# A hand-ordered three-layer attention block: the order within a step set anew, and one more wait ahead of the second layer's stack loads

## The chip, the cores and the metric

The kernel runs on one core of one Trainium2 chip. The metric is device time in microseconds of one execution; lower is better.

## What is computed

The reference is a Flamingo-like block over a batch of 32 sequences of 256 tokens of width 256, with 16 heads of 16:

```python
x = x + tanh(g_xattn[0]) * cross_attention(layernorm(x), ctx, mask)           # 120 keys, scores clipped
x = x + tanh(g_ffn[0])   * recurrent_cell(layernorm(x), ...)                  # a scan over the batch
x = x + tanh(g_xattn[1]) * cross_attention(layernorm(x), ctx, mask, group_prob)  # probabilities times group_prob
x = x + tanh(g_ffn[1])   * (self_attention(x') + top2_of_8_experts(x'))       # x' = layernorm(x)
```

## The kernel before

There are three layers: the first holds the first cross attention and the recurrent cell, the second the second cross attention, the third the self attention and the experts. Each is a loop over the batch. Each engine has its own program, written by hand, and the engines meet only through semaphores; every engine runs its instructions strictly in the order of its list. A step of a layer works on several batch elements at once (`steps`): `m` is the one whose scores are begun, `l = m - 1` the one that is finished, `n = m + 1` the one whose projections are made, `p = m + 2` the one that is loaded and normalised, `r` the recurrent cell's. The lists `first_layer`, `second_layer` and `third_layer`, one of each name per engine, say in which order these pieces stand.

For one batch element the pieces are, in order: `turn_rows` (transpose the normalised rows), `queries` and `keys` (projections; in the third layer in halves), `high` on ScalarE and `queries_low`/`keys_low` on VectorE (split each into two parts), SP's `store_parts` to DRAM and `load_stacks` back into `q_stack` and `k_stack` in another layout (two loads of 512 and 256 KB and six of 60 or 128 KB), `vals`. Then, one step later, `tops` (score products, only to find each row's maximum) and `maximum` on VectorE; `shift_half` (VectorE splits the negated maxima, TensorE transposes them), `shift_half_turned` (ScalarE copies them out of PSUM) and `move_half` (a DMA on ScalarE's queue puts 16 KB of them into four more rows of `q_stack`: the shift row). After it `second` makes the scores again, now transposed and with the shift inside, `exponential` turns them into probabilities (in the first layer VectorE's `clip` stands between, in the second VectorE's `group` follows), and `products` multiplies them with the values, two units at a time, into `o_ps`. A group of `products` is eight matmuls on 32 columns each. Half of an element's `second` and `products` fall in its own step, the rest in the next. `attended_half` copies the result to SBUF, `turn_attended_tile` transposes it, `attended` divides by the sums, and the output projection and residual follow.

The score products go through two PSUM banks in turn: a `tops` waits until the one two before it has been reduced, a `second` until the one two before it has been read. `shift_half` for the second half of the heads waits for the attended tiles, since both use one bank of `work`. The first `second` of each half waits for the shift row:

```python
if i == 0:
    pe.wait_ge(shift_moved.sem, shift_moved.at(L, m, 16 * (g + 1)))
```

POOL makes the masks, `rstd` and the recurrent cell's sums (`recur`) and issues the loads of inputs.

## Time and profile before

| | us |
|---|---|
| median of 3 runs (2797.29 to 2814.32) | 2804.13 |
| the profiled execution's own time | 2810.87 |
| its span, first to last instruction | 2809.2 |
| TensorE busy (91% of the span) | 2558.6 |
| VectorE busy (72%) | 2010.1 |
| ScalarE busy (46%) | 1301.4 |
| mean granted TensorE clock, share of full speed | 0.967 |

The first layer takes up roughly the first 980 us of the span, the second the stretch from there to about 1740, the third the rest. In the rows PE is TensorE's matmuls, PEld its weight loads, DVE VectorE, ACT ScalarE, ACTq and SPq the DMA issues of ScalarE and SP. Lines of instructions give the start and length in us, the line of the code, and in brackets the idle time before and what ended it. Nearly all matmuls have one line, that of a helper, so they are told apart by their tiles.

### The profile page before, as it was taken

To read this page: it belongs to the slowest core of one execution; us is meant where nothing else is said; L and a number is where in the kernel's file an instruction comes from. 1 tells how busy PE (TensorE), PEld (TensorE's weight loads), DVE (VectorE), ACT (ScalarE), POOL (GpSimd) and SP (SyncE) were. 2 spreads that over 40 slices of the span, in tenths; PEclk is the share of its full clock that TensorE was granted. 3 is DMA by queue.
4 is the path that set the end of the run, shared out by engine and by line. 5 is a ranking of instruction groups with operands and counts; after the bars stand their busy time and mean duration, and the time that the engine had idled before them with its cause. 6 is when DMAs were issued, how large, how long until landed. Compare 5 with 4: busy or idle time off the path is not lost.

```text
span 2809.2 us, 63179 instructions
## 1 busy us (share of the span) xinstructions
PE 2558.6 (91%) x18696; PEld 1978.1 (70%) x18696; DVE 2010.1 (72%) x4801; ACT 1301.4 (46%) x2820; POOL 1030.3 (37%) x1175
## 2 busy tenths in 40 slices
PE   2899999999999579898989995699999999999998
PEld 1688888888888456666666663577777777777775
DVE  5777777777776157777777775577777777777774
ACT  0344444444444224444444442265566556565655
POOL 2344445445443445444444441123222322222221
PEclk9899999999999789999999998799999999999998
DMA  4554544545543166666656663445544554445442
GB/s 126 126 134 122 130 125 122 134 116 128 130 124 82 48 156 175 163 161 161 169 157 167 164 167 91 91 104 126 107 106 100 125 110 105 98 120 118 103 97 58
DMA packets 218207, 347.34 MB, mean 124 GB/s; under 512 B 64440, under 2 KB 177248, under 8 KB 205856
## 3 DMA queue, kind: packets, MB, share of 16 engines
q1 hardware_dynamic: 181360, 250.51, 36.6%
q0 software_dynamic: 30144, 91.03, 12.0%
q10 hardware_dynamic: 6640, 5.03, 0.6%
q8 instruction: 32, 0.52, 0.1%
q14 instruction: 31, 0.25, 0.0%
HBM read 218.51 MB, written 124.78 MB: 122 GB/s over the span
## 4 chain that ended last, share of the span: by engine, by line
PE 82%; DMA 8%; DVE 4%; issue 2%; ACT 2%; POOL 1%; SPq 1%; ACTq 0%; DVEq 0%; POOLq 0%
PE dense L1380 24%; PE score L1380 23%; PE work L1380 17%; PE o_ps L1380 10%; DMA q_stack<-shift_t 6%; PE work L1392 3%; PE work L1528 2%; PE work L1616 2%; ACT shift_t L755 1%; PE dense L1616 1%; DMA k_stack<-k_d 1%; DVE probs L1054 1%; ACT att_n L765 1%; PE dense L1392 0%; DVE top L1023 0%
## 5 line engine op out<-in xcount | busy, mean ns | idle before, releaser
L1023 DVE TENSOR_REDUCE top<-score 128x4 f32<-128x480 f32 (+1 forms) x1024 | 661.0, 670 | 344.7 <-PE score L1380 336.4
L733 ACT ACTIVATE probs<-score 128x512 f32<-128x512 f32 (+1 forms) x768 | 434.3, 596 | 312.0 <-PE score L1380 284.9
L1380 PE MATMUL score<-k_stack,q_stack 96*128 96x240 f32 (+1 forms) x1536 | 489.8, 391 | 9.1 <-DMA k_stack<-k_d 7.2
L1380 PE MATMUL dense<-parts_w,turned_parts 128*128 128x512 f32 (+1 forms) x1920 | 496.5, 378 | 0.0
L1380 PE MATMUL score<-q_stack,k_stack 100*120 100x256 f32 (+1 forms) x2048 | 449.7, 319 | 50.4 <-DMA q_stack<-shift_t 46.8
L1380 PEld LDWEIGHTS score<-q_stack,k_stack 100*120 100x120 f32 (+1 forms) x2048 | 324.4, 189 | 158.7 <-issue 49.3
L1380 PEld LDWEIGHTS score<-k_stack,q_stack 96*128 96x128 f32 x1536 | 300.9, 196 | 79.5 <-DVE top L1023 38.7
L1380 PEld LDWEIGHTS dense<-parts_w,turned_parts 128*128 128x128 f32 x1920 | 314.7, 190 | 35.7 <-issue 0.4
L1380 PE MATMUL dense<-turned_parts,parts_w 128*128 128x256 f32 x2304 | 308.6, 286 | 6.2 <-POOL turned_parts L525 6.2
L607 POOL TENSOR_TENSOR rstd<-var_eps,neg_half 128x2 f32<-128x2 f32 x96 | 83.2, 867 | 597.7 <-DVE var_eps L986 597.7
L1380 PEld LDWEIGHTS dense<-turned_parts,parts_w 128*128 128x128 f32 x2304 | 285.9, 189 | 7.6 <-POOL turned_parts L525 6.9
L1380 PE MATMUL o_ps<-probs,vx 128*32 128x256 f32 (+1 forms) x3072 | 234.1, 392 | 0.8 <-ACT probs L725 0.8
L1380 PE MATMUL score<-mask_q,identb 128*128 128x480 bf16 x512 | 195.4, 382 | 26.4 <-DMA k_stack<-k_d 21.6
L599 POOL DMA_DIRECT2D x_res<-x_d x64 | 47.0, 734 | 400.7 <-DVE y L1250 321.2
L725 ACT ACTIVATE probs<-probs 120x512 f32<-120x512 f32 x256 | 156.9, 627 | 76.0 <-DVE probs L1054 74.7
L1068 DVE TENSOR_TENSOR by_layer<-probs,prob_k 120x512 f32<-120x512 f32 x256 | 167.6, 685 | 26.4 <-ACT probs L733 25.8
L1054 DVE SCALAR_TENSOR_TENSOR probs<-score,mask_k 120x512 f32<-120x512 f32 x256 | 170.2, 686 | 18.9 <-PE score L1380 16.8
L755 ACT ACTIVATE shift_t<-work 16x256 fp32r<-16x256 f32 x192 | 71.1, 370 | 202.3 <-PE work L1528 201.3
L750 ACT ACTIVATE att_t<-o_ps 128x512 f32<-128x512 f32 x192 | 110.6, 593 | 93.7 <-PE o_ps L1380 69.0
L1392 PE MATMUL work<-ident,xn 128*128 128x128 f32 x384 | 64.8, 294 | 87.4 <-DVE xn L990 87.4
L1380 PE MATMUL work<-w_wo,att_n 128*128 128x256 f32 x512 | 132.8, 404 | 8.5 <-ACT att_n L765 8.5
L702 ACT ACTIVATE qhl<-work,col_bq 128x256 fp32r<-128x256 f32 x192 | 80.3, 470 | 115.6 <-PE work L1380 115.6
(167 smaller groups left out, 4447.3 us busy)
## 6 DMA issues: line engine op xcount, KB each, us to landing
q_d<-qhl SPq DMA_DIRECT2D x192, 256.0 KB, 2.2
q_stack<-q_d SPq DMA_DIRECT2D x96, 512.0 KB, 4.8
q_stack<-q_d SPq DMA_DIRECT2D x96, 256.0 KB, 5.5
k_stack<-k_d SPq DMA_DIRECT2D x192, 128.0 KB, 7.4
k_stack<-k_d SPq DMA_DIRECT2D x384, 60.0 KB, 5.2
x_d<-y SPq DMA_DIRECT2D x64, 256.0 KB, 3.0
x_in<-x_d POOLq DMA_DIRECT2D x64, 256.0 KB, 3.8
x_res<-x_d POOLq DMA_DIRECT2D x64, 256.0 KB, 3.6
```

The lines of the kernel that those rows point to most:

```text
L607: pool.tensor_tensor(rstd[:], var_eps[:], neg_half[:], ALU.pow).then_inc(rstd_ready.sem, 1)
L702: act.activation(part[:, 0, k, 0:N], work[:, bk, k * S:k * S + N], ACT.Identity, bias=col[f"{b}{L}"][:, k:k + 1]).then_inc(ready.sem, 1)
L725: act.activation(at, at, ACT.Exp, scale=SCALE).then_inc(probs_ready.sem, 1)
L733: act.activation(at, score[0:KQ[L], u % 2, :], ACT.Exp, scale=SCALE).then_inc(probs_ready.sem, 1)
L750: act.activation(att_t[:, 2 * g:2 * g + 2, :], o_ps[:, g, :], ACT.Copy).then_inc(att_t_ready.sem, 1)
L755: act.activation(shift_t[0:H, g, :], work[0:H, 1, 0:S], ACT.Copy).then_inc(shift_t_ready.sem, 1)
L1023: dve.tensor_reduce(top[:, t, heads * j:heads * (j + 1)], score[:, u % 2, 0:heads * keys].rearrange("p (h k) -> p h k", h=heads), AX.X, AL ...
L1054: dve.scalar_tensor_tensor(probs[0:S2, u % NPR, :].rearrange("p (a q) -> p a q", a=2), score[0:S2, u % 2, :].rearrange("p (a q) -> p a q", ...
L1068: dve.tensor_tensor(probs_g[0:S2, u % NPR, :].rearrange("p (a q) -> p a q", a=2), probs[0:S2, u % NPR, :].rearrange("p (a q) -> p a q", a= ...
L1380: return pe.matmul(dst, lhs, rhs, start=start, stop=stop, skip_group_check=True)
L1392: ins = pe.transpose(dst[:, k * S + t * P:k * S + (t + 1) * P], src[:, t, k * P:(k + 1) * P], ident[:])
L1616: ins = pe.transpose(dst[:, g * P:(g + 1) * P], att_t[:, g, t * P:(t + 1) * P], ident[:])
```

## The change

On every engine the lists of the three layers are put in another order; the pieces stay as they are. In the first layer `products` 2 of the element being finished moves to the head of the step, where it follows `products` 0 of the step before; in the third layer `products` 8 and 10, and 12 and 14, now stand next to each other. In the third layer the queries are projected ahead of the keys. In the second layer TensorE's first `shift_half` moves ahead of two `second` and of `vals`, and two `second` stand ahead of the second tile's turn. ScalarE's copies and VectorE's pieces are moved likewise; in the third layer ScalarE's copy of the first shift now stands behind `attended_half` 1 and an expert. POOL's loads move towards the end of its lists. Two waits change: SP's `load_stacks` in the second layer also waits for the first half of the shift row of the element in work, and POOL's `load_group` waits for a later probability product.

```diff
@@ -417,10 +417,12 @@
                 sp.dma_start(dst[n, part].rearrange("(m r) (j t) -> (r j) m t", m=KT, t=N),
                              hl[:, part, :, 0:N].bitcast(F32)).then_inc(parts_stored.sem, 16)
 
-            def load_stacks(L, slot, n):
+            def load_stacks(L, slot, n, m):
 
                 sp.wait_ge(parts_stored.sem, parts_stored.at(L, n))
                 sp.wait_ge(scores_made.sem, scores_made.at(L, n - 2))
+                if L == 1 and m is not None:
+                    sp.wait_ge(shift_moved.sem, shift_moved.at(1, m, 16))
                 queries = q_stack[:, slot].rearrange("p j t -> p (j t)").bitcast(F32)
                 sp.dma_start(queries[0:2 * BOTH], q_d[L][n].rearrange("l r n -> (l r) n")).then_inc(stack_loaded.sem, 16)
                 sp.dma_start(queries[2 * BOTH:3 * BOTH], q_d[L][n, 0]).then_inc(stack_loaded.sem, 16)
...
@@ -586,7 +588,7 @@
                     .then_inc(mask_k_ready.sem, 1)
 
             def load_group(slot, n):
-                pool.wait_ge(probs_g_ready.sem, probs_g_ready.at(1, n - 2))
+                pool.wait_ge(probs_g_ready.sem, probs_g_ready.at(1, n - 1, 1))
                 pool.sem_inc(passed, 1)
                 pool.dma_start(prob_k[0:S2, slot, :], io["prob_t"][n]).then_inc(prob_loaded.sem, 16)
 
...
@@ -608,56 +610,54 @@
 
             def first_layer(slot, m, n, l, r, p, ahead):
                 if n is not None:
+                    rows_mask(0, n)
                     keys_mask(0, 1 - slot, n)
                 if p is not None:
                     spread_root(0, p)
-                if n is not None:
-                    rows_mask(0, n)
+                    load_ctx(0, p)
+                if l is not None:
+                    cell_root(l)
+                if r is not None:
+                    recur(r)
+                if m is not None:
+                    load_residual(0, m)
                 if ahead is not None:
                     load_x(0, ahead)
                 if p is not None:
-                    load_ctx(0, p)
                     load_mask(0, p)
-                if l is not None:
-                    cell_root(l)
-                if r is not None:
-                    recur(r)
-                if m is not None:
-                    load_residual(0, m)
 
             def second_layer(slot, m, n, l, r, p, ahead):
                 if p is not None:
                     before_tanh(p)
-                if n is not None:
-                    load_group(1 - slot, n)
-                if p is not None:
                     gated_previous(p)
                 if n is not None:
-                    keys_mask(1, 1 - slot, n)
+                    rows_mask(1, n)
                 if p is not None:
                     after_tanh(p)
                     spread_root(1, p)
-                if n is not None:
-                    rows_mask(1, n)
+                    load_ctx(1, p)
+                if n is not None:
+                    keys_mask(1, 1 - slot, n)
                 if p is not None:
-                    load_ctx(1, p)
+                    load_mask(1, p)
+                if m is not None:
+                    load_residual(1, m)
                 if ahead is not None:
                     load_x(1, ahead)
-                if p is not None:
-                    load_mask(1, p)
-                if m is not None:
-                    load_residual(1, m)
+                if n is not None:
+                    load_group(1 - slot, n)
...
@@ -812,16 +812,18 @@
                 if l is not None:
                     exponential(1, l, 4)
                     exponential(1, l, 5)
+                if m is not None:
+                    shift_half_turned(1, m, 0)
+                if l is not None:
                     exponential(1, l, 6)
+                if m is not None:
+                    move_half(1, slot, m, 0)
+                if l is not None:
                     exponential(1, l, 7)
-                if m is not None:
-                    shift_half_turned(1, m, 0)
-                    move_half(1, slot, m, 0)
-                if l is not None:
-                    attended_half(1, l, 0)
                 if p is not None:
                     previous_tanh(p)
                 if l is not None:
+                    attended_half(1, l, 0)
                     attended_half(1, l, 1)
...
@@ -876,51 +878,51 @@
                     expert_rows_turned(slot, n)
                 if m is not None:
                     expert(slot, m, 0, 0)
-                    expert(slot, m, 0, 1)
-                if n is not None:
-                    high(2, n, k_made, kh_ready, khl, 0, "bk", S)
+                if l is not None:
+                    attended_half(2, l, 0)
+                if n is not None:
+                    high(2, n, q_made, qh_ready, qhl, 1, "bq", S)
                 if l is not None:
                     exponential(2, l, 8)
                     exponential(2, l, 9)
                     exponential(2, l, 10)
                     exponential(2, l, 11)
                 if n is not None:
-                    high(2, n, q_made, qh_ready, qhl, 1, "bq", S)
+                    high(2, n, k_made, kh_ready, khl, 0, "bk", S)
                 if l is not None:
                     exponential(2, l, 12)
                     exponential(2, l, 13)
                     exponential(2, l, 14)
                     exponential(2, l, 15)
                 if m is not None:
+                    expert(slot, m, 0, 1)
+                if l is not None:
+                    attended_half(2, l, 1)
+                if m is not None:
                     expert(slot, m, 1, 0)
                     shift_half_turned(2, m, 0)
                     move_half(2, slot, m, 0)
-                if l is not None:
-                    attended_half(2, l, 1)
-                    attended_half(2, l, 0)
...
@@ -1657,40 +1662,45 @@
                     ins.then_inc(hx_made.sem, 1)
 
             def first_layer(slot, m, n, l, r, p):
+                if l is not None:
+                    products(0, 1 - slot, l, 2)
                 if m is not None:
                     tops(0, slot, m, 0, l)
+                if n is not None:
+                    turn_rows(0, n)
+                if m is not None:
...
@@ -1741,32 +1749,34 @@
                     second(1, 1 - slot, l, 4, m)
                     second(1, 1 - slot, l, 5, m)
                     products(1, 1 - slot, l, 2)
+                if m is not None:
+                    shift_half(1, m, n, l, 0)
+                if l is not None:
                     second(1, 1 - slot, l, 6, m)
                     second(1, 1 - slot, l, 7, m)
+                if m is not None:
+                    tops(1, slot, m, 4, l)
+                if l is not None:
+                    products(1, 1 - slot, l, 4)
+                if m is not None:
+                    tops(1, slot, m, 5, l)
+                    tops(1, slot, m, 6, l)
+                if l is not None:
+                    products(1, 1 - slot, l, 6)
+                if m is not None:
+                    tops(1, slot, m, 7, l)
+                if l is not None:
+                    turn_attended_tile(1, l, m, 0)
+                if m is not None:
+                    second(1, slot, m, 0, m)
+                    second(1, slot, m, 1, m)
+                if l is not None:
+                    turn_attended_tile(1, l, m, 1)
                 if n is not None:
                     vals(1, n)
                 if m is not None:
-                    shift_half(1, m, n, l, 0)
-                    tops(1, slot, m, 4, l)
-                if l is not None:
-                    products(1, 1 - slot, l, 4)
-                if m is not None:
-                    tops(1, slot, m, 5, l)
-                if l is not None:
-                    products(1, 1 - slot, l, 6)
-                if m is not None:
-                    tops(1, slot, m, 6, l)
-                    tops(1, slot, m, 7, l)
-                if l is not None:
-                    turn_attended_tile(1, l, m, 0)
...
@@ -1818,111 +1828,109 @@
                 ins.then_inc(ebias_made.sem, 1)
 
             def third_layer(slot, m, n, l, r, p):
-                if n is not None:
-                    turn_rows(2, n)
-                if m is not None:
-                    expert(slot, m, l, 0, 0)
+                if m is not None:
                     tops(2, slot, m, 0, l)
                     tops(2, slot, m, 1, l)
+                if n is not None:
+                    turn_rows(2, n)
+                if m is not None:
+                    expert(slot, m, l, 0, 0)
+                    tops(2, slot, m, 2, l)
                     expert(slot, m, l, 0, 1)
+                    tops(2, slot, m, 3, l)
                 if l is not None:
                     products(2, 1 - slot, l, 6)
                 if m is not None:
-                    tops(2, slot, m, 2, l)
+                    tops(2, slot, m, 4, l)
+                if n is not None:
+                    queries_half(n, 1 - slot, 0)
+                if m is not None:
+                    tops(2, slot, m, 5, l)
+                if n is not None:
+                    queries_half(n, 1 - slot, 1)
+                if m is not None:
+                    tops(2, slot, m, 6, l)
+                    tops(2, slot, m, 7, l)
+                if n is not None:
+                    keys_half(n, 1 - slot, 0)
+                if l is not None:
+                    second(2, 1 - slot, l, 8, m)
+                if m is not None:
                     expert(slot, m, l, 1, 0)
-                    tops(2, slot, m, 3, l)
-                    expert(slot, m, l, 1, 1)
-                    tops(2, slot, m, 4, l)
-                if n is not None:
-                    keys_half(n, 1 - slot, 0)
-                if m is not None:
-                    tops(2, slot, m, 5, l)
-                if n is not None:
-                    keys_half(n, 1 - slot, 1)
-                if m is not None:
-                    tops(2, slot, m, 6, l)
-                if n is not None:
-                    queries_half(n, 1 - slot, 0)
-                if m is not None:
-                    tops(2, slot, m, 7, l)
-                if l is not None:
-                    second(2, 1 - slot, l, 8, m)
-                if m is not None:
-                    expert(slot, m, l, 2, 0)
                 if l is not None:
                     second(2, 1 - slot, l, 9, m)
                     second(2, 1 - slot, l, 10, m)
                 if n is not None:
-                    queries_half(n, 1 - slot, 1)
+                    keys_half(n, 1 - slot, 1)
                 if l is not None:
                     second(2, 1 - slot, l, 11, m)
+                if m is not None:
+                    expert(slot, m, l, 1, 1)
+                if l is not None:
+                    second(2, 1 - slot, l, 12, m)
                     products(2, 1 - slot, l, 8)
-                    second(2, 1 - slot, l, 12, m)
                     products(2, 1 - slot, l, 10)
                     second(2, 1 - slot, l, 13, m)
                 if m is not None:
+                    shift_half(2, m, n, l, 0)
+                if l is not None:
+                    second(2, 1 - slot, l, 14, m)
+                if m is not None:
+                    expert(slot, m, l, 2, 0)
+                if l is not None:
+                    second(2, 1 - slot, l, 15, m)
+                if m is not None:
                     expert(slot, m, l, 2, 1)
-                if l is not None:
-                    second(2, 1 - slot, l, 14, m)
-                if m is not None:
+                    tops(2, slot, m, 8, l)
+                    tops(2, slot, m, 9, l)
+                if l is not None:
+                    products(2, 1 - slot, l, 12)
+                    products(2, 1 - slot, l, 14)
+                if m is not None:
+                    tops(2, slot, m, 10, l)
+                    tops(2, slot, m, 11, l)
                     expert(slot, m, l, 3, 0)
-                if l is not None:
-                    second(2, 1 - slot, l, 15, m)
-                if m is not None:
-                    tops(2, slot, m, 8, l)
-                if l is not None:
-                    products(2, 1 - slot, l, 12)
-                if m is not None:
-                    tops(2, slot, m, 9, l)
-                    shift_half(2, m, n, l, 0)
-                    tops(2, slot, m, 10, l)
-                if l is not None:
-                    products(2, 1 - slot, l, 14)
-                if m is not None:
-                    tops(2, slot, m, 11, l)
+                    tops(2, slot, m, 12, l)
                     expert(slot, m, l, 3, 1)
-                    tops(2, slot, m, 12, l)
                     tops(2, slot, m, 13, l)
+                if l is not None:
+                    turn_attended_tile(2, l, m, 0)
                 if n is not None:
                     vals_tile(n, m, 1 - slot, 0)
                 if m is not None:
                     tops(2, slot, m, 14, l)
-                if l is not None:
-                    turn_attended_tile(2, l, m, 0)
+                if n is not None:
+                    vals_tile(n, m, 1 - slot, 1)
                 if m is not None:
                     tops(2, slot, m, 15, l)
                 if l is not None:
                     turn_attended_tile(2, l, m, 1)
                 if m is not None:
+                    expert(slot, m, l, 4, 0)
                     second(2, slot, m, 0, m)
```

## Rows read from the trace of the kernel before

**Rows 1.** Busy time by stretch: 400 us of first, second, third layer; columns named in the head line.
```profile
core 0: us, PE busy (x) PEld busy (x) DVE busy (x) ACT busy (x) POOL busy (x), PEclk, DMA share, GB/s
400.00:800.00 400.00, 396.80 (x3100) 342.65 (x3100) 304.27 (x743) 183.73 (x389) 186.09 (x224) 1.00 0.48 125
1100.00:1500.00 400.00, 359.08 (x2777) 258.29 (x2778) 306.62 (x703) 164.65 (x330) 190.82 (x230) 0.97 0.62 163
2100.00:2500.00 400.00, 398.82 (x2755) 295.17 (x2755) 299.41 (x746) 239.10 (x547) 111.47 (x104) 1.00 0.47 110
```

**Rows 2.** Chain of waits, four steps (two second, two third layer): start us, us, what.
```profile
1231.46 4.79 DMA q_stack<-shift_t
...
1297.32 6.27 DMA q_stack<-shift_t
...
2305.17 5.15 DMA q_stack<-shift_t
...
2788.77 2.24 DMA q_stack<-shift_t
```

**Rows 3.** Instructions in order of time, a usual second-layer step, SP and TensorE.
```profile
1230.97 0.50 SPq L425 DMA_DIRECT2D q_stack<-q_d  x1
...
1234.71 0.60 PE L1616 MATMUL work<-ident,att_t 128*128 128x128 f32 x4
1236.37 0.49 PE L1380 MATMUL score<-q_stack,k_stack 100*120 100x256 f32 x2 [1.06 <-DMA q_stack<-shift_t]
```

**Rows 4.** Instructions in order of time, another second-layer step: ScalarE, SP, TensorE.
```profile
1074.32 0.64 ACTq L760 DMA_DIRECT2D q_stack<-shift_t  x1
...
1075.78 0.51 SPq L425 DMA_DIRECT2D q_stack<-q_d  x1
...
1077.57 0.60 PE L1616 MATMUL work<-ident,att_t 128*128 128x128 f32 x4
1078.04 0.49 PE L1380 MATMUL score<-q_stack,k_stack 100*120 100x256 f32 x2
...
1079.23 0.66 PE L1616 MATMUL work<-ident,att_t 128*128 128x128 f32 x4 [0.48 <-DVE att L1080]
```

**Rows 5.** Busy time by stretch, second layer: 29 steps; three steps; one; one.
```profile
1038.69:1697.74 659.05, 594.88 (x4642) 427.55 (x4641) 505.96 (x1155) 273.80 (x551) 308.11 (x372) 0.98 0.63 165
...
1104.55:1170.18 65.63, 60.21 (x482) 43.25 (x481) 52.27 (x122) 28.36 (x57) 32.59 (x40) 1.00 0.66 172
...
1284.02:1308.91 24.89, 21.48 (x162) 15.60 (x161) 18.28 (x43) 9.44 (x20) 11.73 (x15) 0.93 0.59 151
1061.02:1082.49 21.47, 20.11 (x162) 14.42 (x161) 17.59 (x42) 9.45 (x20) 11.10 (x14) 1.00 0.63 177
```

**Rows 6.** Chain of waits in one third-layer step: TensorE's pieces.
```profile
2272.11 0.57 PE o_ps L1380 x8
2272.68 0.43 PE score L1380
...
2274.56 0.70 PE dense L1380 x3
...
2276.58 0.23 PE score L1380
...
2283.59 1.00 PE o_ps L1380 x16
```

**Rows 7.** Instructions in order of time, the same third-layer step: TensorE, ScalarE, SP.
```profile
2273.49 0.64 PE L1380 MATMUL o_ps<-probs,vx 128*32 128x256 f32 x8
...
2277.68 0.48 PE L1380 MATMUL score<-q_stack,k_stack 100*128 100x256 f32 x2
...
2273.84 0.64 ACTq L760 DMA_DIRECT2D q_stack<-shift_t  x1
2274.60 1.08 ACT L750 ACTIVATE att_t<-o_ps 128x512 f32<-128x512 f32 x2 [0.79 <-PE o_ps L1380]
2275.58 0.84 ACT L870 ACTIVATE att_n<-dense,comb 128x256 f32<-128x256 f32 x2
...
2274.31 0.51 SPq L425 DMA_DIRECT2D q_stack<-q_d  x1
```

More of the change, by code:

```diff
@@ L626, in first_layer @@
                     load_residual(0, m)
+                if ahead is not None:
+                    load_x(0, ahead)
+                if p is not None:
+                    load_mask(0, p)
             def second_layer(slot, m, n, l, r, p, ahead):
@@ L649, in second_layer @@
                     load_residual(1, m)
+                if ahead is not None:
+                    load_x(1, ahead)
+                if n is not None:
+                    load_group(1 - slot, n)
             def third_layer(slot, m, n, l, r, p, ahead):
@@ L1327, in third_layer @@
                     values(2, 1 - slot, n)
-                    logits(n)
                 if m is not None:
@@ L1689, in first_layer @@
                 if m is not None:
+                    shift_half(0, m, n, l, 0)
+                    tops(0, slot, m, 6, l)
                     tops(0, slot, m, 7, l)
-                    shift_half(0, m, n, l, 0)
-                if r is not None:
-                    gate_half(r, 0, 0)
                 if l is not None:
@@ L1707, in first_layer @@
                     turn_back(0, l, m)
-                if n is not None:
-                    vals(0, n)
+                if r is not None:
+                    gate_half(r, 1, 1)
+                if m is not None:
+                    second(0, slot, m, 2, m)
                 if l is not None:
@@ L1712, in first_layer @@
                     att_project_half(0, l, 1)
-                if m is not None:
-                    second(0, slot, m, 2, m)
-                if r is not None:
-                    gate_half(r, 1, 1)
                 if m is not None:
@@ L1763, in second_layer @@
                     second(1, slot, m, 0, m)
+                    second(1, slot, m, 1, m)
                 if l is not None:
                     turn_attended_tile(1, l, m, 1)
+                if n is not None:
+                    vals(1, n)
                 if m is not None:
-                    second(1, slot, m, 1, m)
+                    shift_half(1, m, n, l, 1)
                     second(1, slot, m, 2, m)
-                    shift_half(1, m, n, l, 1)
                 if l is not None:
@@ L1923, in third_layer @@
                     expert_bias(n)
-                if m is not None:
-                    products(2, slot, m, 4)
             def body(L, slot, m, n, l, r, p):
```

126 lines of the change are left out of this document (59 added, 67 removed).

## The prediction, made before the changed kernel was run

> **What bounds the kernel now.** I read the busy times by stretch first, then the chain of waits inside one step, then the instructions in order of time around what the chain named. In steady stretches of the first and third layer TensorE is busy for 396.8 and 398.8 of 400 us at full clock: those layers are as long as TensorE's list, and only a shorter list or a new stall changes them. In the second layer it is busy for 359.1 of 400 us, VectorE for 306.6, and the granted clock is 0.97 [rows 1]. That is where there is something to win.
>
> The chain of a second-layer step shows what is late: TensorE's transposes of the shift, ScalarE's copy, then a DMA of 4.79 us that carries the 16 KB shift row into `q_stack`, then the first `second` [rows 2]. That DMA is issued at 1231.46, 0.49 us behind the first stack load on SP's queue (1230.97). TensorE starts the turn of the attended tile at 1234.71 and only 1.66 us later, at 1236.37, the first `second`; the list says it waited 1.06 us for the row [rows 3]. With no load about, at the end of the kernel, the same transfer takes 2.24 us [rows 2]. So half of its time is the loads ahead of it.
>
> The trace holds one step in which the loads happened to leave late: row at 1074.32, first load 1.46 us behind it at 1075.78. There `second` starts 0.47 us after the turn (1077.57 to 1078.04), 1.19 us sooner, and the next thing late is VectorE's `attended`: 0.48 us before the second tile's turn [rows 4]. That step took 21.47 us, against 65.63/3 = 21.88 for three usual ones. The 29 steps from 1038.69 to 1697.74 took 659.05, or 22.73 each: the mean is above the usual step because some steps lose the clock. In the step from 1284.02 to 1308.91 (24.89 us, granted clock 0.93) the row took 6.27 us [rows 2, 5]: TensorE stood idle longer, and part of the work behind the gap ran at the lower level (1.2 GHz) instead of 2.4.
>
> **The change, part by part.** Nothing is computed differently; instructions keep their count and size.
>
> *The second layer's new wait.* SP holds the eight stack loads until the row's first half has landed. Queued behind it on SP are the stores of `y` and `x2` and the next step's parts. `y` is made about ten us after the loads, so only the loads move. They are wanted at the next step's first `tops`. The row itself goes earlier: `shift_half` now stands ahead of two `second` and ahead of `vals`, and on ScalarE the issue lies under an exponential. By the list it leaves some 1.5 us sooner in the step and, landing in 2.24 to 2.5 us, lets the loads go about 1.4 us later than now. I cost the delay at nothing: the cover is the second half of the step. If the row took 4.79 us as now, the loads would land about as the next `tops` wants them; each us beyond is a us per step.
>
> What the removed wait is worth: at most the 1.19 us, at least nothing, if other waits take all of it. The natural case gives 21.88 - 21.47 = 0.41 us [rows 4, 5]. The new list goes on from there: two `second` instead of one cover VectorE's tile, and `vals` stands ahead of the second `shift_half`. Against it, only one `tops` now covers ScalarE's copy of the attended half, and the first exponential behind the shift's copy comes later. I take 0.5 us, near the measured 0.41: 30 x 0.5 = 15 us (bounds 0 and 36).
>
> The clock: 29 x (22.73 - 21.88) = 24.5 us are lost above the usual step [rows 5]. Without a gap of two us no step should fall to the lower level; I take 22 (bounds 5, if the small waits still add up to a fall, and 24.5). Second layer: -37 us.
>
> *Products with probabilities side by side.* A lone group of eight costs 0.57 us on the chain and two groups in a row 1.00, so the second costs 0.43; and a score product beside such a group takes 0.43 where it takes 0.23 elsewhere [rows 6]. A merge thus saves 0.14 surely and up to 0.34; I take 0.24. The first layer loses one lone group per step (2 joins 0), the third two (10 joins 8, which a `second` parted, and 14 joins 12); the second none. 32 x 0.24 x 3 = 23 us, on TensorE's own list where it is full, so it counts in full unless a new stall stands in front. With the other moves in these two layers (tops further apart from the reductions that they wait for; a few copies now on the edge) I give 2 us a layer more: first -10, third -19 (bounds for both: 0 and -45).
>
> *POOL's list.* The loads of `prob_k`, `x_in`, `hx` and masks go to the end of the step, in the first layer behind `recur`. All are wanted half a step later or more, so they cost nothing; `prob_k` also leaves the train of stack loads. If one were late, it would show as a TensorE wait of whole us, which I see no reason for.
>
> *The third layer's shift row.* Here the order turns against itself. Now the row leaves at 2273.84, 0.47 us ahead of the first load (2274.31) and before products 14 end (2273.49 + 0.57 = 2274.06); its consumer starts at 2277.68, 3.84 us after the issue, and hardly ever waits, but once the row took 5.15 us there [rows 2, 7]. In the new list ScalarE copies the shift behind `attended_half` 1 (1.08/2 = 0.54) and one `expert` (0.84), and that half must wait for products 14. With the shift's own copy and the latencies, put at 0.5 together, the row leaves 1.9 us after those products. The loads hang on the stored parts, which keep their place beside these products within half a us, and there is no new wait for them here. So the row goes out some 1.7 us behind the loads. From products 14 to its consumer TensorE has six `tops` (0.23), three expert halves and two `vals` (0.70 each) and two turns (at most 0.47): 1.4 + 3.5 + 0.9 = 5.8 us [rows 4, 6, 7]. The row has 5.8 - 1.9 = 3.9 us. What it takes behind loads, rows bound from 2.24 (not held up) to 6.27. I take the 4.79 of the usual second-layer step, the nearest case: a row behind the first load. The stall is 0.9, rounded down to 0.8 for the slack in the count: 31 x 0.8 = +25 us (bounds 0 and 31 x 2.4 = 74).
>
> By the Trainium skill (DMA: Bandwidth & Descriptors, Queues, rings and completion order) each DMA engine goes round the queues that have work, a whole packet from one before the next. By that the small row waits for one packet, not for the whole train, and the stall would be near nothing, third layer -19. The row of 5.15 us, issued ahead of the loads and held up all the same, speaks for waits longer than that [rows 2]; no row shows a transfer of this size issued well inside the train.
>
> **Sum.** -37 - 10 - 19 + 25 = -41 us. The profiled execution took 2810.9 us, which gives 2770; the median of the runs, 2804.1, lies 0.24% below it, so I forecast 2763 us. A measurement of this kernel can tell about 0.5%, 14 us, from no change.
>
> **Rivals.**
> 1. *The third layer's row is held up by the whole train (slower).* Place: the first `second` of each third-layer step. Price at 6.27 us: 2.4 us a step, 74 us, and a gap of that length cost second-layer steps the clock (24.89 instead of 21.88); if one step in three falls so, another 31/3 x 2 = 20. Sum: -66 + 94 = +28, 2832 us; with no fall of the clock +8. It decides from a stall of 66/31 = 2.1 us. For it: the issue behind the loads. Against: 16 KB in few packets. Chance 0.14.
> 2. *The second layer's gain goes to the next wait.* ScalarE's half and VectorE's tile become what `turn_attended_tile` and `shift_half` wait for, several small gaps still add to a lower clock. -5 there, the rest as forecast: -5 - 29 + 25 = -9, 2795 us, no change to be seen. For it: the step that lost the DMA wait kept two thirds of its time [rows 4]. Chance 0.17.
> 3. *No stall in the third layer* (the page's rule, or loads later than I count): -66, 2738 us. For it: 3.9 us is well above 2.24. Chance 0.2.
> 4. My forecast: chance 0.49, own range 2740 to 2785.
>
> **How the numbers follow.** Faster by over 0.5%: 0.49 + 0.2, less 0.02 for the forecast's edge, and a few of rival 2's: 0.70. Within 0.5%: most of rival 2 and the mild end of rival 1: 0.17. Slower: 0.13. The range reaches from rival 3 with the removed wait at a little over 0.5 us (2735) to just past rival 2 and the mild form of rival 1 (2812).
>
> **What would show it.** Second layer: the wait of score products for `q_stack<-shift_t` gone, the row's landing at 2.3 to 2.6 us, SP's first load behind it, a step of 21.2 to 21.5 us and a clock of 1.00 in nearly all windows; wrong if the steps stay at 21.9 or a wait for `k_stack` appears at the first `tops`. Third layer: the row issued behind SP's first load, and a wait for `q_stack<-shift_t` of 0.5 to 1 us ahead of the first `second`; steps some 0.2 us longer than now, or 0.6 shorter if the wait isn't there. Lone groups of products: one fewer per step in the first layer and two fewer in the third. First layer: steps 0.3 us shorter with no wait for the row. The prediction is wrong if the third layer's wait is over two us or its clock falls.

## The result and the profile after

The changed kernel takes 2907.8 us (median of 4 runs, 2901.9 to 2917.4), the kernel before 2807.2 beside it: ratio 1.036 (95% interval 1.032 to 1.041), slower. The forecast was 2763 us and faster. The profiled execution's span is 2915.7 us, 106.5 more than before.

Busy time by stretch answers to [rows 1]; the last line is 29 second-layer steps, as the first of [rows 5]. Columns are those of [rows 1].
```profile
400.00:800.00 400.00, 397.46 (x3225) 357.22 (x3224) 324.74 (x779) 191.72 (x402) 194.71 (x235) 1.00 0.51 131
1100.00:1500.00 400.00, 377.73 (x2965) 263.84 (x2965) 336.23 (x740) 172.07 (x352) 203.79 (x243) 1.00 0.64 174
2100.00:2500.00 400.00, 358.99 (x2317) 273.20 (x2316) 249.82 (x637) 203.60 (x462) 91.64 (x86) 0.91 0.43 93
1015.03:1640.14 625.11, 590.21 (x4642) 411.92 (x4641) 524.34 (x1158) 269.07 (x551) 313.55 (x373) 1.00 0.65 174
```
The second layer's time is as forecast: TensorE does its 4642 matmuls in 625 us where it took 659, at a full clock. The third, where TensorE had been busy for 398.8 of 400 us, now has it idle for 41, at a granted clock of 0.91.

A step's length is read from one copy per step of ScalarE, from its first and last start and its count: `hx` for the first layer, `comb_t` for the third. First the two lines of the kernel before, then those after.
```profile
L719 ACT ACTIVATE hx<-dense x22: 597/597/598, 320.8 to 884.3; 128x512 f32<-128x512 f32 x22
...
L845 ACT ACTIVATE comb_t<-work x25: 380/382/383, 1880.3 to 2632.9; 96x256 fp32r<-96x256 f32 x25
```
```profile
L719 ACT ACTIVATE hx<-dense x23: 597/597/601, 319.9 to 887.6; 128x512 f32<-128x512 f32 x23
...
L847 ACT ACTIVATE comb_t<-work x22: 380/381/383, 1871.0 to 2648.3; 96x256 fp32r<-96x256 f32 x22
```
First layer: 563.5/21 = 26.83 us before, 567.7/22 = 25.80 after. Third: 752.6/24 = 31.36 before, 777.3/21 = 37.01 after. The same count on `att_n` gives 22.78 and 21.58 for the second.

Where the third layer's time went: TensorE's waits in 2100 to 2500 us (total, times, longest).
```profile
PE score L1385 <- DMA q_stack<-shift_t: 41.0, 11, 4.3
```
One third-layer step in order of time answers to [rows 7]; its first line is `products` 12 and 14.
```profile
2255.74 1.07 PE L1385 MATMUL o_ps<-probs,vx 128*32 128x256 f32 x16
2256.02 0.50 SPq L427 DMA_DIRECT2D q_stack<-q_d  x1
2256.62 0.52 SPq L428 DMA_DIRECT2D q_stack<-q_d  x1
2257.24 2.76 SPq L432 DMA_DIRECT2D k_stack<-k_d  x6
2258.47 0.65 ACTq L760 DMA_DIRECT2D q_stack<-shift_t  x1
2266.42 0.50 PE L1385 MATMUL score<-q_stack,k_stack 100*128 100x256 f32 x2 [3.41 <-DMA q_stack<-shift_t]
```
Two pieces of the chain of waits answer to the third-layer lines of [rows 2].
```profile
2258.47 7.83 DMA q_stack<-shift_t
2294.30 8.74 DMA q_stack<-shift_t
```
The shift row goes out 2.45 us behind the first load, while the k loads are being issued, and takes 7.8 us; the first `second` stands 3.41 us waiting.

Behind the wait the clock falls. In the same step, from 2267.69 to 2270.84 us the granted clock is 0.51 (the 1.2 GHz level), and three matmuls of an expert take 1.48 us where they took 0.86 ahead of the wait.
```profile
2267.69:2270.84 3.15, 3.15 (x11) 2.57 (x10) 2.89 (x13) 1.50 (x6) 0.00 (x0) 0.51 0.08 26
...
2257.31 0.86 PE L1385 MATMUL dense<-parts_w,turned_parts 128*128 128x512 f32 x3
...
2269.36 1.48 PE L1385 MATMUL dense<-parts_w,turned_parts 128*128 128x512 f32 x3
```

The difference per step and layer adds up: first layer -1.03 x 32 = -33, second -1.20 x 30 = -36, third +5.65 x 31 = +175: +106 us, the difference of the two spans.

### The profile page after: what moved, and what is told of

It reads as the page before. It is cut to its first block, busy times and chain, and to the rows that moved or that the text cites. A ratio compares the mean times of both kernels' runs of the same rounds, so it can differ in the third digit from the quotient of the medians.

```text
span 2915.7 us, 63205 instructions
## 1 busy us (share of the span) xinstructions
PE 2582.0 (89%) x18696; PEld 2026.9 (70%) x18696; DVE 2038.2 (70%) x4801; ACT 1307.4 (45%) x2820; POOL 1035.9 (36%) x1175
## 4 chain that ended last, share of the span: by engine, by line
PE 75%; DMA 10%; issue 5%; ACT 4%; DVE 3%; POOL 2%; SPq 1%; ACTq 0%; DVEq 0%; POOLq 0%
PE dense L1385 22%; PE score L1385 19%; PE work L1385 15%; PE o_ps L1385 10%; DMA q_stack<-shift_t 8%; PE work L1397 3%; PE work L1621 2%; PE work L1533 2%; ACT shift_t L755 1%; ACT y L872 1%; ACT probs L733 1%; DMA k_stack<-k_d 1%; ACT att_t L750 1%; ACT att_n L765 1%; DVE by_layer L1070 1%
## 5 line engine op out<-in xcount | busy, mean ns | idle before, releaser
L1385 PE MATMUL score<-q_stack,k_stack 100*120 100x256 f32 (+1 forms) x2048 | 473.8, 329 | 117.0 <-DMA q_stack<-shift_t 112.1
L1385 PE MATMUL dense<-parts_w,turned_parts 128*128 128x512 f32 (+1 forms) x1920 | 548.4, 405 | 0.0
L1385 PEld LDWEIGHTS score<-q_stack,k_stack 100*120 100x120 f32 (+1 forms) x2048 | 355.1, 199 | 204.8 <-issue 146.6
L1385 PE MATMUL score<-k_stack,q_stack 96*128 96x240 f32 (+1 forms) x1536 | 474.9, 389 | 9.5 <-DMA k_stack<-k_d 6.0
L1385 PEld LDWEIGHTS dense<-parts_w,turned_parts 128*128 128x128 f32 x1920 | 343.1, 209 | 33.2
L1235 DVE SCALAR_TENSOR_TENSOR by_layer<-dense,comb,by_layer 128x256 f32<-128x256 f32 x128 | 56.1, 480 | 248.1 <-PE dense L1385 248.1
L609 POOL TENSOR_TENSOR rstd<-var_eps,neg_half 128x2 f32<-128x2 f32 x96 | 76.8, 800 | 407.0 <-DVE var_eps L988 407.0
L1385 PE MATMUL o_ps<-probs,vx 128*32 128x256 f32 (+1 forms) x3072 | 215.6, 390 | 4.1 <-ACT probs L725 4.0
L1070 DVE TENSOR_TENSOR by_layer<-probs,prob_k 120x512 f32<-120x512 f32 x256 | 191.2, 768 | 17.6 <-ACT probs L733 14.5
L567 POOL TENSOR_TENSOR by_layer<-by_layer,y 128x512 f32<-128x512 f32 x32 | 40.7, 1273 | 313.4 <-ACT y L872 313.4
```

The costliest lines, as they stand in the source:

```text
L609: pool.tensor_tensor(rstd[:], var_eps[:], neg_half[:], ALU.pow).then_inc(rstd_ready.sem, 1)
L1070: dve.tensor_tensor(probs_g[0:S2, u % NPR, :].rearrange("p (a q) -> p a q", a=2), probs[0:S2, u % NPR, :].rearrange("p (a q) -> p a q", a= ...
L1385: return pe.matmul(dst, lhs, rhs, start=start, stop=stop, skip_group_check=True)
```

## The experiments

Two theories stood at first: the third layer's row sits behind SP's loads, and the gap costs clock as well; or the new third-layer list is itself the longer one. All times below are medians; the ratio is to the kernel before, run on the same chip.

**The row issued early** (e2), everything else as changed:
```diff
+                if m is not None:
+                    shift_half_turned(2, m, 0)
+                    move_half(2, slot, m, 0)
                 if l is not None:
                     attended_half(2, l, 1)
                 if m is not None:
                     expert(slot, m, 1, 0)
-                    shift_half_turned(2, m, 0)
-                    move_half(2, slot, m, 0)
```


> The changed kernel with one piece of ScalarE's third-layer list moved: the copy of the first shift half and its DMA issue stand ahead of the second attended half and the expert behind it. Loads are not held. Theory (the row's packets queue behind those of the loads that were issued ahead of it): the row is issued about 2.8 us earlier in the step, 0.3 to 0.8 us ahead of the first load, and lands in 2.3 to 4.8 us, before the 7 us that its consumer now leaves it; no wait, 2710 to 2745 us. Rival (the loads slow the row whenever they overlap it, whatever the order): it still takes 6 to 8 us and the step keeps 0 to 1 us of wait, 2740 to 2780. Rival (the list itself is longer): 2795.


Measured: 2724.5 us, ratio 0.970 (0.965 to 0.975). It beats both kernels, and no run below is clearly faster. The stretch of the third layer:
```profile
2100.00:2500.00 400.00, 400.00 (x2816) 306.47 (x2816) 305.37 (x769) 246.22 (x561) 110.51 (x104) 1.00 0.52 112
```
The row and the loads of one step, in order of time:
```profile
2262.26 0.51 SPq L427 DMA_DIRECT2D q_stack<-q_d  x1
2262.45 0.64 ACTq L760 DMA_DIRECT2D q_stack<-shift_t  x1
2262.87 0.52 SPq L428 DMA_DIRECT2D q_stack<-q_d  x1
```
The copy that measures the step:
```profile
L847 ACT ACTIVATE comb_t<-work x26: 379/381/381, 1878.3 to 2645.7; 96x256 fp32r<-96x256 f32 x26
```
No wait, no fall of the clock, 767.4/25 = 30.70 us a step. The place of one copy in ScalarE's list is worth 183 us. The row even left 0.19 us behind the first load, not ahead of it as expected; what matters is that the second load and the k loads come after it. Its first packet moved when 0.56 MB of SP's had (mean of 22 steps), about the one load of 512 KB.

**The third layer's old lists** (e3) under the new first two layers:
```diff
-            def third_layer(...):    # as changed, on POOL, ScalarE, VectorE and TensorE
+            def third_layer(...):    # as before, on all four
```


> First and second layer as changed, the third layer's lists of all engines as before. Theory: the first two layers keep their gain of 1.0 us x 32 and 1.2 us x 30 and the third layer is back at 31.3 us a step: 2807 - 68 = 2739 us (2725 to 2750). Rival (the third layer's lower clock is a consequence of the denser work in the two layers ahead of it, not of its own gaps): the clock in the third layer stays near 0.93 and the kernel takes 2800 us or more.


Measured: 2748.1 us, 0.978 (0.973 to 0.983), third-layer step 31.30 at a clock of 1.00. The lower clock doesn't come from the denser layers ahead. Against e2 the new third-layer list without its stall is 0.6 us a step the shorter: the second theory falls.

**The old kernel with the row late** (e6):
```diff
                     expert(slot, m, 1, 0)
-                    shift_half_turned(2, m, 0)
-                    move_half(2, slot, m, 0)
                 if l is not None:
                     attended_half(2, l, 1)
                     attended_half(2, l, 0)
                 if m is not None:
+                    shift_half_turned(2, m, 0)
+                    move_half(2, slot, m, 0)
                     expert(slot, m, 1, 1)
```


> The kernel before with one piece moved: in the third layer ScalarE copies the first shift half and issues the row behind both attended halves instead of ahead of them; everything else is as before. Theory (queueing behind the loads): the row is issued some 1.8 us behind the first load instead of 0.5 us ahead of it, takes 6.5 to 8 us, and the first second-pass product, 3.84 us behind the old issue, waits 4.5 to 6 us a step; with 2 us of clock, 31 x 6.5 to 8: 3010 to 3055 us. Rival (the row's small packets pass between the loads'): it lands in 2.3 to 3.5 us, the wait is 0.7 to 2 us and the kernel takes 2830 to 2870 us. Rival (the time was lost by the new list and not by the row): 2807 us, no change.


Measured: 3041.4 us, 1.081 (1.073 to 1.088). The move alone makes the loss, in a list that is otherwise the old one. TensorE's waits in 2100 to 2500 us:
```profile
PE score L1380 <- DMA q_stack<-shift_t: 53.7, 10, 6.5
```
One step in order of time:
```profile
2267.86 0.50 SPq L425 DMA_DIRECT2D q_stack<-q_d  x1
2268.46 0.52 SPq L426 DMA_DIRECT2D q_stack<-q_d  x1
2269.10 0.65 ACTq L760 DMA_DIRECT2D q_stack<-shift_t  x1
2277.43 0.79 PE L1380 MATMUL score<-q_stack,k_stack 100*128 100x256 f32 x2 [5.95 <-DMA q_stack<-shift_t]
```

**The second layer's wait given to the third as well** (e1):
```diff
-                if L == 1 and m is not None:
-                    sp.wait_ge(shift_moved.sem, shift_moved.at(1, m, 16))
+                if L >= 1 and m is not None:
+                    sp.wait_ge(shift_moved.sem, shift_moved.at(L, m, 16))
```


> The changed kernel with the loads of the third layer held back too until the first half of the shift row has landed. Theory (the row sits behind SP's loads, 3.66 us of wait a step and a lower clock behind each gap): the row lands in 2.3 to 2.8 us, the wait for q_stack<-shift_t is gone, the third layer's step falls from 36.9 to 30.5 to 31 us at a clock of 1.00, and the kernel takes 2908 - 31 x 6.1 = 2720 us (2705 to 2740). Rival (the new third-layer list is itself longer): only the wait goes, 31 x 3.66 = 113 us, 2795 us, with a step near 33. Rival (the held loads come too late): a wait of the first score products for k_stack or q_stack takes its place, and the kernel stays above 2800 us.


Measured: 2811.6 us, 1.000 (0.997 to 1.003). My theory's number missed; the third line of the expectation held. The row is fast, but it is issued late, so the loads are late. TensorE's waits in the same stretch:
```profile
PE score L1385 <- DMA k_stack<-k_d: 21.7, 11, 2.2
```
Row, first load and the next step's first wait, in order of time:
```profile
2245.79 0.64 ACTq L760 DMA_DIRECT2D q_stack<-shift_t  x1
2248.04 0.51 SPq L427 DMA_DIRECT2D q_stack<-q_d  x1
...
2261.72 0.73 PE L1385 MATMUL score<-k_stack,q_stack 96*128 96x512 f32 x2 [2.05 <-DMA k_stack<-k_d]
```
The row lands within 2.25 us of its issue, and the next step's first `tops` waits 2.05 us for `k_stack`.

**The wait between the two q loads and the six k loads** (g1), row issued as late as in the changed kernel:
```diff
                 sp.dma_start(queries[2 * BOTH:3 * BOTH], q_d[L][n, 0]).then_inc(stack_loaded.sem, 16)
+                if L == 2 and m is not None:
+                    sp.wait_ge(shift_moved.sem, shift_moved.at(2, m, 16))
```


> The changed kernel (row issued late) with a wait for the row's landing in the third layer placed between SP's two loads of q_stack and the six of k_stack. Theory (first come, first served: the row's packets move when those of every load issued ahead of it have moved): 768 KB instead of some 1.27 MB are ahead of the row, of which all but about 0.2 MB have moved by then; it lands in 2.5 to 4.3 us instead of 8.1, its wait is gone, the k_stack loads start some 4 us later than in the changed kernel but need no second wait for the queries: a wait for k_stack of 0 to 1.5 us, step 30.7 to 32.5, 2725 to 2785 us. Rival (any load in flight slows the row alike): it still takes 6 us or more and the wait stays near 2 us or above, and with k_stack late too the kernel takes over 2810 us.


Measured: 2732.3 us, 0.972 (0.966 to 0.978); no wait for the row nor for `k_stack`.

**One expert less ahead of the copy** (h2), without any wait in the third layer:
```diff
                     attended_half(2, l, 1)
                 if m is not None:
-                    expert(slot, m, 1, 0)
                     shift_half_turned(2, m, 0)
                     move_half(2, slot, m, 0)
+                    expert(slot, m, 1, 0)
                     expert(slot, m, 1, 1)
```


> The changed kernel with one expert less ahead of ScalarE's copy of the third layer's shift: it stands directly behind the second attended half, so the row is issued 0.84 us sooner, some 1.6 us behind the first load. Theory (first come, first served): two of the six k_stack loads, and not four, are ahead of the row, 1.0 to 1.1 MB instead of 1.27; it lands in 5 to 6.3 us, the wait is 0 to 1.0 us a step and the clock falls seldom: step 30.7 to 32, 2725 to 2765 us. Rival (a row that is issued behind the loads waits for the whole train): the landing moves by no more than the 0.84 us, the wait stays at 2.7 us or more, 2830 us or more.


Measured: 2826.0 us, 1.004 (1.001 to 1.006); wait 23.5 us in 12 steps, 2.0 each. Between the two expectations, and too long for mine. Packets show why. Each fence is what moved from SP's first load to just before the row's first packet, then in a stretch that holds all of the row's 20 packets (q1 is SP's queue, q10 ScalarE's; packets, MB, share of the DMA engines). Changed kernel, 2256 to 2263.5 and to 2265 us:
```profile
q1 hardware_dynamic: 230, 1.27, 88.4%
...
q1 hardware_dynamic: 42, 0.17, 92.3%
q10 hardware_dynamic: 20, 0.02, 9.2%
```
h2, 2276 to 2282 and to 2284.5 us:
```profile
q1 hardware_dynamic: 207, 1.02, 73.1%
...
q1 hardware_dynamic: 76, 0.31, 105.6%
q10 hardware_dynamic: 20, 0.02, 7.1%
```
g1, 2275 to 2278.5 and to 2279.5 us:
```profile
q1 hardware_dynamic: 103, 0.71, 87.9%
...
q1 hardware_dynamic: 25, 0.07, 34.1%
q10 hardware_dynamic: 20, 0.02, 8.5%
```
In g1 the row's issue and SP's release by its landing are 3.7 us apart:
```profile
2276.66 0.64 ACTq L762 DMA_DIRECT2D q_stack<-shift_t  x1
2280.37 2.74 SPq L434 DMA_DIRECT2D k_stack<-k_d  x6
```
The row's packets begin when about the bytes of the loads issued ahead of it have moved: 768 KB of q loads in g1, with two k loads of 128 KB in h2, with three or four in the changed kernel. That much is first come, first served. What the expectation left out is that the 20 packets don't always go together: from the first to the last pass 2.0 us in the step shown of h2, 0.7 in that of g1. So h2's landing is 7.4 us (mean of 28 pieces of the chain) and not my 5 to 6.3. What spreads them out is not shown; loads behind the row alone don't, for in e2, with seven loads behind it, the mean is 0.6 us, as in g1 with none.

**The second layer's wait taken out of e2** (g2) **and put alone into the old kernel** (g4):
```diff
-                if L == 1 and m is not None:
-                    sp.wait_ge(shift_moved.sem, shift_moved.at(1, m, 16))
```


> The kernel with the third-layer row issued early (2724.5 us), without the new wait of SP in the second layer. Theory (the new order alone sends the row some 3 us ahead of the loads, which hang on the stored parts, so that the added wait holds nothing): no change, 2715 to 2735 us, and no wait for the row in the second layer. Rival (the added wait is what frees the row): the second layer loses 0.5 to 1.2 us a step again, 2740 to 2765 us.

> The kernel before with the new wait of SP in the second layer alone, no order changed. Theory (the row was behind the first load): it lands in 2.3 to 2.6 us, its wait of 1.4 us a step and the lower clock go, the loads leave 2.8 us later and are still there for the next step's first score products: step 21.3 to 21.7, 2765 to 2780 us. Rival (the held loads come late, as they did in the third layer): a wait for k_stack of 0.5 to 2 us, 2800 us or more.


Measured: g2 2726.1 us, 0.970 (0.964 to 0.976), e2 2724.5, second-layer step 21.49. g4 2783.5 us, 0.991 (0.988 to 0.993), step 21.74. Either the new order or the wait alone frees the row in this layer; together they bring no more. In the changed kernel's step at 1219.05 the row leaves 3.1 us ahead of the first load (1222.15), and in g2 the loads come just as late without the wait (row at 1216.25, first load at 1219.37).

**Products apart again, in e2** (g3; `products` 2 in the first layer, 8 and 12 in the third):
```diff
-                if l is not None:
-                    products(0, 1 - slot, l, 2)
...
                     second(0, 1 - slot, l, 4, m)
+                    products(0, 1 - slot, l, 2)
...
-                    second(2, 1 - slot, l, 12, m)
                     products(2, 1 - slot, l, 8)
+                    second(2, 1 - slot, l, 12, m)
                     products(2, 1 - slot, l, 10)
...
+                    products(2, 1 - slot, l, 12)
                     tops(2, slot, m, 9, l)
-                    products(2, 1 - slot, l, 12)
                     products(2, 1 - slot, l, 14)
```


> The kernel with the third-layer row issued early (2724.5 us), with the groups of products apart again: in the first layer products 2 behind the fifth score product, in the third products 8 and 10, and 12 and 14, each with one score product between. Theory (a merge saves 0.24 us): first layer's step 0.24 us longer (0.14 to 0.34), third layer's 0.48 (0.28 to 0.68), 32 x 0.72 = +23 us, 2747 us. Rival (the first layer's 1.0 us a step came from the merge): the first layer's step 0.7 to 1.0 us longer, 2763 to 2775 us in all. Rival (TensorE's neighbours matter less than the chain said): under 0.1 us a merge, 2733 us or less.


Measured: 2802.2 us, 0.998 (0.995 to 1.000). Third layer 31.38 a step, +0.68 for two merges. First layer 27.59, +1.8: no clean test, for ScalarE's list now has the first attended half at its head and stood there until `products` 2 came.

**The first layer, one thing at a time.** h3 is g3's first-layer edit with ScalarE's attended half behind an exponential as well; h4 pairs the first four `tops` of e2 as before; h1 puts only the merge into the old kernel.
```diff
 h3 (ScalarE)
-                    attended_half(0, l, 0)
...
                     exponential(0, l, 4)
+                    attended_half(0, l, 0)
 h4 (TensorE, on e2)
                     tops(0, slot, m, 0, l)
+                    tops(0, slot, m, 1, l)
                     turn_rows(0, n)
-                    tops(0, slot, m, 1, l)
+                    tops(0, slot, m, 2, l)
+                    tops(0, slot, m, 3, l)
                     turn_recurrent(r)
-                    tops(0, slot, m, 2, l)
                     keys(0, n)
-                    tops(0, slot, m, 3, l)
 h1 (TensorE, on the kernel before)
+                    products(0, 1 - slot, l, 2)
                     tops(0, slot, m, 0, l)
...
                     second(0, 1 - slot, l, 4, m)
-                    products(0, 1 - slot, l, 2)
```


> The kernel with the third-layer row issued early (2724.5 us), with products 2 of the first layer alone put back behind the fifth score product, and ScalarE's first attended half put back behind an exponential so that ScalarE doesn't stand waiting for it. Theory (the 1.87 us a step lost when the products were put back without that were ScalarE's waiting): first layer's step 0.2 to 0.4 us longer than 25.73, 2734 us. Rival (the merge itself is worth more): 0.8 us a step or more, 2750 us or more.

> The kernel with the third-layer row issued early (2724.5 us), with the first four products of the first layer's score pass in pairs again, as before, instead of singly between other work. Theory (pairs make TensorE wait for VectorE's reductions in pieces too short for the list of waits, and that is where the first layer's undersized term lies): first layer's step 0.4 to 0.8 us longer than 25.73, 2737 to 2750 us. Rival (the place of these products is worth nothing): under 0.15 us, 2729 us or less.

> The kernel before with one piece of the first layer moved: products 2 of the element being finished stand at the head of the step, behind products 0 of the step before. Theory (a merge is worth 0.3 us, as the third layer's two merges were worth 0.63 together, and the rest of the first layer's 1.05 us comes from other moves): step 26.84 less 0.2 to 0.4 us, 2795 us. Rival (the merge alone brings the 1.05 us): step 25.8 us, 2771 us.


Measured: h3 2732.3 us, 0.971 (0.968 to 0.974), first-layer step 26.09; h4 2731.0, 0.970 (0.967 to 0.973), step 26.01; h1 2811.6, 1.000 (0.998 to 1.002), step 26.87. With e2's 566.6/22 = 25.75 (25.68 to 25.80 in the other kernels with this first layer) the merge, with ScalarE's move that goes with it, is worth 0.34 us in the new list; alone it is worth nothing in the old, where TensorE is busy for 392.8 instead of 396.8 of 400 us: what it saved came back as gaps. Tops in pairs cost 0.26, less than I expected. Of the first layer's 1.03 us these two explain 0.6; for the rest (the projections, the values, the gates, VectorE's order) no run stands.

## Why the prediction was wrong, point by point

- **The third layer's stall** is the step that failed: 0.8 us, +25 us, with no term for the clock. The place and the mechanism were right; the mis-sized term is the row's landing, taken as "the 4.79 of the usual second-layer step", and 8.1 us on average. 4.79 is a row behind one load; here, by the bytes, two q loads and three or four k loads went ahead. Nor was 6.27 an upper bound: the trace of before holds no row that waited behind k loads, so no row of it bounded this case. The bytes could be read in it, though: in its second-layer steps with one load of 0.52 MB ahead, the row's first packet moved after 0.48 to 0.61 MB. The rest of the count held: the row left 1.66 us behind products 14 (2256.81 to 2258.47), where 1.9 was counted, and TensorE came to it 4.5 us later (2263.01), where 3.9 was. The "some 1.7 us behind the loads" became 2.45 because the first load now leaves 0.79 us ahead of the end of those products and not 0.25 behind it; but in h2, at 1.7, the wait was still 2.0. Measured wait: 41.0 us in 400/37.01 = 10.8 steps, 3.8 each, +117 us.
- **The clock behind the gap** was priced only in rival 1, at one step in three. TensorE's busy time per step is 358.99/10.81 = 33.2 us against 30.7 in e2 for the same instructions: 2.5 us a step, 78 us, since part of the work behind each gap runs at the lower level (1.2 instead of 2.4 GHz; granted clock 0.91). Three other kernels give the price for other gaps: 1.8 us of wait and +1.2 in e1 (for `k_stack`), 2.0 and +1.1 in h2, 5.2 and +2.4 in e6 against the list of before.
- **Rival 1** named the place, the clock and the point from which it decides, a stall of 2.1 us; at 3.8 it decided. Its 2832 us used the 6.27 and a third of the steps, and so was 100 us short in this layer; in all it was 76 short, as the first layer gained more than forecast.
- **Rival 3** rested on a rule of the Trainium skill (DMA: Bandwidth & Descriptors, Queues, rings and completion order): each DMA engine goes round its queues, a packet from one before the next. What the prediction drew from it, a row that waits for one packet, no run with several loads ahead of the row bears out: from the row's issue (2258.47) to 2263.5, just before its first packet, the sixteen engines moved nothing but packets of SP's queue, and 1.27 MB in all had gone ahead. The page's packet is a group, typically of 9 to 17 descriptors. How the profile's packets (230 in that stretch, some 14 on each engine) fall into such groups no row here shows.
- **The second layer**, -37 us: measured -1.20 x 30 = -36, clock 1.00 as said. That the sum fits so well is partly luck: against the usual step of before, 21.88, the new 21.58 saves 0.3 us a step and not 0.5, 9 us for 15, and the clock gave back the other 27 where 22 were put. Its cause was half right: the row does leave the loads' shadow, but by the order as much as by the wait. The next things late are ScalarE and VectorE by 0.2 to 0.4 us each, so rival 2 did not come true.
- **The products**, -19 us in the third layer: measured 31.36 - 30.70 = 0.66 a step, -20. (By its own terms, 32 x 0.48 and 2 more, the forecast should have read -17.) A merge measured 0.34, the upper end of the bounds. The first layer's -10 was -33: the merge 0.34 and not 0.24, the `tops` apart 0.26 where I gave a few hundredths, and 0.4 that stay open.
- **POOL's list** and the held loads of the second layer: no wait, as costed. But in e1 the same wait cost 1.8 us a step, so "nothing" held for the second layer's early row only.

With the measured terms the sum is -33 - 36 - 20 + 117 + 78 = +106 us.

## What to carry to other kernels

A small transfer that is issued behind bulk loads, on another queue too, is to be priced by the bytes that will stand ahead of it, counted from the issue times, not by the longest case that the trace happens to hold; and a wait on a full engine is to be priced with the clock behind it. When a small transfer gates the bound engine, issue it ahead of the bulk loads rather than holding all of them: the first gained 3%, the second only moved the wait to the loads. Holding only the last six gained nearly as much (g1). A copy stands in a strictly ordered list behind everything that the piece ahead of it waits for.

## What the runs showed that was not expected

A 16 KB transfer on ScalarE's queue is not served beside SP's, but behind what SP issued before it. Means of the third-layer steps from 1900 to 2600 us, read from the packets:

| | loads issued ahead, MB | moved before its first packet, MB | from issue to first packet, us | first to last of its 20 packets, us |
|---|---|---|---|---|
| e2 | 0.52 | 0.56 | 3.3 | 0.6 |
| g1 | 0.79 | 0.78 | 2.0 | 0.6 |
| e6 | 0.92 | 0.91 | 3.7 | 1.9 |
| h2 | 1.05 | 1.03 | 3.9 | 1.9 |
| changed | 1.18 to 1.31 | 1.33 | 5.6 | 0.9 |

The third column follows the second; what sets the last is open. And merging two groups of products, 0.34 us in one order, was worth nothing in another where TensorE then met its next small wait sooner.
